# Cross-attention and mixture-of-experts block on one core: GpSimd silent in the choice, batch 1's values moved, thirteen downs as three fp32r products, eight more clips on ScalarE

## Chip, cores and metric

One core of a Trainium2 chip. The metric is the device time of one execution in microseconds, lower is better. The kernel before takes 111.05 us, the median of three runs (110.85 to 111.10).

## What is computed

```python
x = x + xattn(layernorm(x), ctx)          # x: 2 x 512 x 128, ctx: 2 x 32 x 96, 16 heads of 8
n = layernorm(x)
xn = n * rsqrt(mean(n * n) + eps) * norm_scale
logits = xn @ wg + bg                     # 16 experts
vals, idx = top_k(logits, 4)
gate_full = one_hot(idx) weighted with softmax(vals)
h = einsum('th,ehd->etd', xn, w1) + b1    # every expert on every token
a = minimum(h[..., ::2], 7); b = clip(h[..., 1::2], -7, 7)
s = a * sigmoid(1.702 * a) * (b + 1)
y = einsum('eti,eih->eth', s, w2) + b2
out = x + n + einsum('eth,te->th', y, gate_full)
```

The second block gets the normalised n, and adds to it.

## The kernel before, in words

The program is written by hand, engine by engine: each of the five blocks (`sync`, `gpsimd`, `vector`, `scalar`, `tensor`) is an instruction list in a fixed order, with semaphores between them. No scheduler moves anything, so the order in a block is the order in which its engine works, and an instruction that waits holds up all behind it.

**Attention** (0 to 20 us). Both batches are normalised, transposed and projected. `scores`, `shift` (which subtracts a maximum), `exponential`, then per batch the denominators, `values` (TensorE, line 993) and `combine`, which leaves x + attention. The `pr` tiles hold the exponentials.

**Second norm and choice.** `moments_2`, `renormalise`, `transpose_xn`, `high_part` and `low_part` give xn as a pair of fp32r tiles, `xh` + `xlo`. `choose`, `find` and `weigh` (VectorE, lines 582 to 634) take the four best of the 16 logits and write the softmax weights into `gate`. `td` is the difference to the largest logit, `te` its exponential. The gates are transposed and brought to all partitions, for the first three experts by TensorE, for the others through DRAM (`broadcast_gate`, 256 KB each, eight buffers).

**Experts.** A step n (0 to 31) is one expert on one batch of 512 tokens: n = 16 b + e. On TensorE `up(n)` is six fp32r products: three for the odd half of h (bank `HB`) and three for the even half (bank `HA`), high times high, low times high, high times low. `down(n)` is one product in plain fp32, weights `w2_sb`, added up in bank `ACC`, and stands behind `up(n + 3)`. Between them:

- ScalarE: `activate(n)`, the gelu `ge` of the even half (L836).
- `bt`, the clip of the odd half: one instruction on VectorE (`upper`, L640), or, for the n in `ON_SCALAR` (0, 2, 3, 4, 6, 7, 10, 11), two on ScalarE (L845, L848).
- VectorE: `gated(n)`, pg = clip times gate (L653, L657), and `product(n)`, sg = ge times pg (L667). In `step(n)` the order is `upper(n)`, `product(n - 1)`, `gated(n)`.

GpSimd casts and splits what must be there early: `split(e)` writes the low half of w1 (L365), `add_bias` adds a bias to x (L357), `power_12` is a power for the norm, `te` of batch 1.

After step 15 ScalarE copies the sum of batch 0 (L913) and makes the four `base` tiles of batch 1 (L793). At the end `product(31)` and the last down run in two halves of 256 tokens.

## Time and profile before

| | |
|---|---|
| median of three runs | 111.05 us |
| the profiled execution | 111.11 us |
| its span (first to last instruction) | 109.3 us |
| TensorE busy | 102.4 us, 94% of the span |
| VectorE busy | 92.7 us, 85% |
| ScalarE busy | 57.4 us, 53% |
| GpSimd busy | 40.5 us, 37% |
| granted TensorE clock | 1.00 in every stretch |
| chain that ended last | TensorE 70%, VectorE 13%, GpSimd 5%, ScalarE 5% |

The chain of waits is followed back from the last instruction: at each step to what released it. Engines are PE (TensorE), DVE (VectorE), ACT (ScalarE), POOL (GpSimd). A duration overlaps the start of the next instruction on the same engine by some 0.08 us on VectorE, so what an instruction costs its engine is read from the starts. The 1.8 us between span and time lie around the execution.

### The profile page before, as it was taken

Reading aid. Unit: us, or ns where it says so; the run is one execution under the profiler, and the core shown is the slowest. Engines: PE = TensorE matmul, PEld = TensorE weight load, DVE = VectorE, ACT = ScalarE, POOL = GpSimd, SP = SyncE. Lnnn points to the kernel's source line nnn. Section 1 sums busy time; section 2 is a strip of 40 time slices with the busy share of each in tenths; the row PEclk is TensorE's granted clock in tenths of the full one; section 3 lists DMA queues with packets and bytes.
Section 4 is the critical chain, followed back from the end, with each engine's and each line's share of the span. In section 5 each row is a group of like instructions: output and inputs, shape, how many; then the busy total and the mean of one; then the engine's idle time right before and its main releaser. Section 6 shows DMA issues by size and latency. Waiting matters only on the chain.

```text
span 109.3 us, 1521 instructions
## 1 busy us (share of the span) xinstructions
PE 102.4 (94%) x427; PEld 65.1 (60%) x428; DVE 92.7 (85%) x221; ACT 57.4 (53%) x108; POOL 40.5 (37%) x62
## 2 busy tenths in 40 slices
PE   5989999979899999899999999999999999999980
PEld 2563454458284866577666766666667666666640
DVE  0798998997999999478999999988887888888871
ACT  4233685997959581995489624319422532224300
POOL 1474999399479909990450000004000000000000
DMA  3899991000001798403200008995254320000002
GB/s 102 267 223 288 293 332 32 3 0 0 0 0 51 256 316 283 163 33 103 67 0 3 0 20 252 300 286 190 109 197 124 106 64 0 0 0 0 0 0 96
DMA packets 8759, 12.46 MB, mean 114 GB/s; under 512 B 1120, under 2 KB 4240, under 8 KB 8752
## 3 DMA queue, kind: packets, MB, share of 16 engines
q1 hardware_dynamic: 8464, 12.08, 36.0%
q10 hardware_dynamic: 288, 0.30, 0.8%
q8 instruction: 3, 0.05, 0.2%
q14 instruction: 4, 0.03, 0.1%
HBM read 11.79 MB, written 0.59 MB: 113 GB/s over the span
## 4 chain that ended last, share of the span: by engine, by line
PE 70%; DVE 13%; POOL 5%; ACT 5%; issue 4%; DVEq 0%; POOLq 0%; ACTq 0%
PE bank L1149 21%; PE bank L1109 11%; PE bank L1110 10%; PE bank L1113 10%; PE bank L929 4%; POOL w1l L365 3%; PE bank L974 3%; PE bank L962 2%; DVE pg L653 2%; ACT w1h L816 2%; PE bank L953 2%; POOL r L371 1%; PE bank L980 1%; PE bank L1008 1%; PE bank L995 1%
## 5 line engine op out<-in xcount | busy, mean ns | idle before, releaser
L836 ACT ACTIVATE ge<-bank,b_sb 128x512 f32<-128x512 f32 x32 | 21.8, 684 | 27.7 <-PE bank L1113 27.6
L1109 PE MATMUL bank<-xh,w1h 128*128 128x512 f32 x64 | 34.3, 537 | 0.4 <-POOL w1l L365 0.4
L1149 PE MATMUL bank<-sg,w_sb 128*128 128x512 f32 x62 | 31.5, 594 | 0.0
L1110 PE MATMUL bank<-xh,w1l 128*128 128x512 f32 x64 | 25.4, 397 | 0.0
L1113 PE MATMUL bank<-xlo,w1h 128*128 128x512 f32 x64 | 25.3, 396 | 0.0
L667 DVE SCALAR_TENSOR_TENSOR sg<-ge,pg 128x512 f32<-128x512 f32 x31 | 22.4, 723 | 0.3
L640 DVE TENSOR_SCALAR bt<-bank,b1p 128x512 f32<-128x512 f32 x24 | 17.9, 748 | 4.5 <-PE bank L1113 4.5
L1109 PEld LDWEIGHTS bank<-xh,w1h 128*128 128x128 f32 x64 | 12.1, 188 | 8.2 <-DVE bt L640 3.1
L1110 PEld LDWEIGHTS bank<-xh,w1l 128*128 128x128 f32 x64 | 12.1, 189 | 6.5 <-issue 4.8
L657 DVE SCALAR_TENSOR_TENSOR pg<-bt,gates 128x512 f32<-128x512 f32 x23 | 15.7, 683 | 0.0
L1149 PEld LDWEIGHTS bank<-sg,w_sb 128*128 128x128 f32 x62 | 11.5, 188 | 4.3 <-issue 1.4
L1113 PEld LDWEIGHTS bank<-xlo,w1h 128*128 128x128 f32 x64 | 12.0, 188 | 2.9
L365 POOL TENSOR_TENSOR w1l<-w_sb,w1h 128x256 fp32r<-128x256 f32 x16 | 12.5, 814 | 2.0 <-DVE gate L633 1.9
L448 POOL TENSOR_TENSOR o_sb<-sum,baseT 128x512 f32<-128x512 f32 x1 | 1.3, 1285 | 18.3 <-ACT sum L913 18.3
L346 POOL TENSOR_TENSOR mxd<-mx,pk 128x512 fp32r<-128x512 f32 x7 | 7.6, 1111 | 0.4 <-DVE mx L494 0.4
L929 PE MATMUL bank<-warm 128*128 128x512 bf16 x15 | 6.0, 530 | 1.2 <-DVE warm L676 1.2
L653 DVE SCALAR_TENSOR_TENSOR pg<-bt,gates 128x512 f32<-128x512 f32 x6 | 4.1, 687 | 2.6 <-ACT bt L848 2.6
L848 ACT ACTIVATE bt<-bt,two_l 128x512 f32<-128x512 f32 x8 | 5.8, 723 | 0.3
L845 ACT ACTIVATE bt<-bank,lmb 128x512 f32<-128x512 f32 x8 | 5.4, 679 | 0.7 <-PE bank L1113 0.7
L785 ACT ACTIVATE pr<-bank 128x512 f32<-128x512 f32 x8 | 4.3, 598 | 2.6 <-PE bank L974 2.5
L816 ACT CAST w1h<-w_sb 128x256 fp32r<-128x256 f32 x16 | 5.5, 409 | 0.0
L494 DVE TRANSPOSE_TENSOR_REDUCE mx<-bank 128x16 f32<-128x512 f32 x8 | 5.0, 685 | 0.5 <-PE bank L962 0.5
(124 smaller groups left out, 122.9 us busy)
## 6 DMA issues: line engine op xcount, KB each, us to landing
gates<-gate_rows SPq DMA_DIRECT2D x29, 256.0 KB, 4.1
w_sb<-in_w SPq DMA_DIRECT2D x4, 512.0 KB, 5.9
w_sb<-in_w SPq DMA_DIRECT2D x4, 256.0 KB, 6.2
x_sb<-in_x SPq DMA_DIRECT2D x1, 256.0 KB, 3.5
out<-o_sb SPq DMA_DIRECT2D x1, 256.0 KB, 3.5
out<-o_sb SPq DMA_DIRECT2D x2, 128.0 KB, 1.8
cx<-in_ctx ACTq DMA_DIRECT2D x1, 160.0 KB, 3.3
pk<-in_first SPq DMA_DIRECT2D x1, 148.5 KB, 2.9
```

Of the source, the lines that this page charges most:

```text
L346: nc.gpsimd.tensor_tensor(mxd[:, g].rearrange("p (n t) -> p n t", t=SQ), mx[:, b, g].unsqueeze(2).to_broadcast([P, NB, SQ]), par("token_ma ...
L365: nc.gpsimd.tensor_tensor(w1_of(w1l, e), w1_of(w1_sb, e), w1_of(w1h, e).bitcast(FP32), ALU.subtract).then_inc(w1l_made, 1)
L640: nc.vector.tensor_scalar(bt[n % NS][:], HB[n % 2][:], b1p[:, n % E:n % E + 1], LIMIT + 1.0, ALU.add, ALU.min).then_inc(bt_made, 1)
L657: nc.vector.scalar_tensor_tensor(pg[n % 2][:], bt[n % NS][:], 1.0 - LIMIT, weights[:], ALU.max, ALU.mult).then_inc(pg_made, 1)
L667: nc.vector.scalar_tensor_tensor(sg[n % NS][:], ge[n % NS][:], GELU_AT_LIMIT, pg[n % 2][:], ALU.min, ALU.mult).then_inc(sg_made, 1)
L816: nc.scalar.copy(w1_of(w1h, e), w1_of(w1_sb, e)).then_inc(w1h_made, 1)
L836: nc.scalar.activation(ge[n % NS][:], HA[n % 2][:], ACT.Gelu_apprx_sigmoid, bias=b1_sb[:, n % E:n % E + 1]).then_inc(ge_made, 1)
L929: nc.tensor.matmul(bank[at][:], warm[:, 0:P], warm[:], start=True, stop=True)
L1109: nc.tensor.matmul(dst[:], high, xh[:, b], start=True, stop=False)
L1110: nc.tensor.matmul(dst[:], low, xh[:, b], start=False, stop=False)
L1113: nc.tensor.matmul(dst[:], high, xlo[:, b], start=False, stop=True).then_inc(done, 1)
L1149: nc.tensor.matmul(ACC[b][:], w2_sb[:, e], sg[n % NS][:], start=False, stop=last, skip_group_check=True).then_inc(down_done, 1)
```

## The change

- **Downs.** For the steps 16 to 28 (`THREE`) `down(n)` is three fp32r products: high weights with high `sg`, low weights with high `sg`, high weights with low `sg`. ScalarE makes `w2h` (four `high_down`) and, in each step, `sgh` (`high_product(n - 1)`, after `activate(n)`). VectorE makes `w2l` (four `low_down`) and `sgl` (`low_product(n - 2)`, after `product(n - 1)`). There are two buffers of each, freed by the down of two steps earlier. w2h and the others lie where `pr` lay, so `high_down` waits for the last reader of `pr`.
- **Clips.** Steps 17, 19, 20, 22, 23, 25, 26 and 28 (`LATE`) clip on ScalarE, ahead of `activate(n)`. VectorE's `gated(n)` then moves from step n to step n + 1.
- **Values of batch 1** from between `odd_half(2)` and the gates to right behind the denominators of batch 1; `even_half(2)` goes ahead of the gates.
- **GpSimd.** `add_bias(2)` from behind the first four splits to ahead of `power_12(0)`. Gate 0 is cleared by ScalarE, gate 1 by GpSimd after split 11; the b2 instructions wait for the choice.
- **ScalarE.** In front of `choice(0)` only the first half of clip 0. `upper(6)` and `high_down(0)` ahead of the four xn of batch 1, `activate(6)` behind them.
- **TensorE in the front.** `project(0)` ahead of the products for the values; one warm-up less; `add_x(0)` later, `combine(0)` ahead of `shift(6)`.

```diff
@@ -48,7 +48,7 @@
 K = 4
-WARM = (9, 1)
+WARM = 9
 TOP = 8
@@ -80,11 +80,13 @@
 RING = 8
-ON_SCALAR = (0, 2, 3, 4, 6, 7, 10, 11)
+ON_SCALAR = (0, 2, 3, 4, 6, 7, 10, 11, 17, 19, 20, 22, 23, 25, 26, 28)
 ON_VECTOR = tuple(n for n in range(STEPS) if n not in ON_SCALAR)
...
 GH, GH2, GL = SQ, 2 * SQ, 3 * SQ
+LATE = tuple(n for n in ON_SCALAR if n > E)
+THREE = tuple(range(E, STEPS - 3))
 Q = 4
@@ -139,13 +142,20 @@
         xlT = sb("xlT", [D, B, N])
-        qT = sb("qT", [D, B, N])
+        with nc.sbuf_tensor("qT", [D, B, N], FP32) as qT:
+            pass
+        gate = sb("gate", [P, B, T, P])
         mx = sb("mx", [P, B, G, NB])
...
             pass
-        gate = sb("gate", [P, B, T, P])
         gX = sb("gX", [P, B, N], FP32R)
-        pr = sb("pr", [P, B, G, N])
+        o_sb = sb("o_sb", [D, B, N])
+        with nc.sbuf_tensor("pr", [P, B, G, N], FP32) as pr:
+            pass
+        w2h = sb("w2h", [I, len(THREE), D], FP32R)
+        w2l = sb("w2l", [I, len(THREE), D], FP32R)
+        sgh = [sb(f"sgh{s}", [I, N], FP32R) for s in range(2)]
+        sgl = [sb(f"sgl{s}", [I, N], FP32R) for s in range(2)]
         den = sb("den", [P, N])
@@ -409,6 +420,7 @@
                                     ALU.subtract).then_inc(wgl_made, 1)
+            add_bias(2)
             power_12(0)
@@ -416,23 +428,20 @@
                 split(e)
-            add_bias(2)
-            pool.wait_ge(shifted_psum, B * G)
-            for b in range(B):
-                nc.gpsimd.memset(gate[:, b], 0.0).then_inc(gate_set, 1)
+            pool.wait_ge(gate_made, 1)
             pool.wait_ge(b2_in, 48)
...
             pool.wait_ge(b2x_made, 2)
-            pool.wait_ge(gate_made, 1)
             for e in range(4, 7):
...
+            nc.gpsimd.memset(gate[:, 1], 0.0).then_inc(gate_set, 1)
             power_12(2)
@@ -667,11 +676,30 @@
+            def low_down(h):
+                dve.wait_ge(w2h_made, h + 1)
+                at = slice(h * Q, min((h + 1) * Q, len(THREE)))
+                nc.vector.tensor_tensor(w2l[:, at], w2_sb[:, at], w2h[:, at].bitcast(FP32), ALU.subtract
+                                        ).then_inc(w2l_made, 1)
+
+            def low_product(n):
+                i = THREE.index(n)
+                dve.wait_ge(sgh_made, i + 1)
+                if i >= 2:
+                    dve.wait_ge(down_done, THREE[i - 2] + 1)
+                nc.vector.tensor_tensor(sgl[i % 2][:], sg[n % NS][:], sgh[i % 2][:].bitcast(FP32),
+                                        ALU.subtract).then_inc(sgl_made, 1)
+
             def step(n):
...
                     upper(n)
+                if n - 1 in LATE:
+                    gated(n - 1)
                 product(n - 1)
-                gated(n)
+                if n - 2 in THREE:
+                    low_product(n - 2)
+                if n not in LATE:
+                    gated(n)
@@ -721,16 +749,24 @@
             step(5)
+            low_down(0)
             step(6)
...
             step(8)
+            low_down(1)
             choose(1)
...
             weigh(1)
-            for n in range(11, STEPS):
+            step(11)
+            step(12)
+            low_down(2)
+            step(13)
+            step(14)
+            low_down(3)
+            for n in range(15, STEPS):
                 step(n)
@@ -838,20 +874,43 @@
-                i = ON_SCALAR.index(n)
+                below(n)
+                above(n)
+
+            def below(n):
                 act.wait_ge(hb_psum, n + 1)
...
                                      scale=-1.0).then_inc(below_made, 1)
-                act.wait_ge(below_made, i + 1)
+
+            def above(n):
+                act.wait_ge(below_made, ON_SCALAR.index(n) + 1)
                 nc.scalar.activation(bt[n % NS][:], bt[n % NS][:], ACT.Relu, bias=two_l[:], scale=-1.0
...
+            def high_down(h):
+                act.wait_ge(ov_psum, B)
+                act.wait_ge(den_psum, 3)
+                act.wait_ge(w2_in[h], 16)
+                at = slice(h * Q, min((h + 1) * Q, len(THREE)))
+                nc.scalar.copy(w2h[:, at], w2_sb[:, at]).then_inc(w2h_made, 1)
+
+            def high_product(n):
+                i = THREE.index(n)
+                act.wait_ge(sg_made, n + 1)
+                if i >= 2:
+                    act.wait_ge(down_done, THREE[i - 2] + 1)
+                nc.scalar.copy(sgh[i % 2][:], sg[n % NS][:]).then_inc(sgh_made, 1)
+
             def step(n):
+                if n in ON_SCALAR and n > E:
+                    upper(n)
                 activate(n)
-                if n in ON_SCALAR:
+                if n in ON_SCALAR and n < E:
                     upper(n)
+                if n - 1 in THREE:
+                    high_product(n - 1)
@@ -866,6 +925,9 @@
                 high_half(e)
+            act.wait_ge(zero_set, 1)
+            act.wait_ge(scores_psum, B)
+            nc.scalar.copy(gate[:, 0], zero[:].unsqueeze(2).to_broadcast([P, T, P])).then_inc(gate_set, 1)
             exponential(4)
@@ -883,24 +945,32 @@
             act.wait_ge(two_l_set, 1)
-            upper(0)
+            below(0)
             choice(0)
...
             activate(0)
+            above(0)
             activate(1)
...
                 step(n)
+            upper(6)
+            high_down(0)
             renormalise_1(0, 2)
             renormalise_1(2, T)
-            step(6)
+            activate(6)
             high_part(2)
...
             step(8)
-            for n in range(9, 13):
-                step(n)
+            high_down(1)
+            step(9)
+            step(10)
+            high_down(2)
+            step(11)
+            high_down(3)
+            step(12)
             bases(0)
@@ -1145,24 +1215,35 @@
                     pe.wait_ge(w2_in[e // Q], 16)
+                if n in THREE:
+                    i = THREE.index(n)
+                    pe.wait_ge(w2l_made, e // Q + 1)
+                    pe.wait_ge(sgh_made, i + 1)
+                    nc.tensor.matmul(ACC[b][:], w2h[:, e], sgh[i % 2][:], start=False, stop=False,
+                                     skip_group_check=True)
+                    nc.tensor.matmul(ACC[b][:], w2l[:, e], sgh[i % 2][:], start=False, stop=False,
+                                     skip_group_check=True)
+                    pe.wait_ge(sgl_made, i + 1)
+                    nc.tensor.matmul(ACC[b][:], w2h[:, e], sgl[i % 2][:], start=False, stop=False,
+                                     skip_group_check=True).then_inc(down_done, 1)
+                    return
                 pe.wait_ge(sg_made, n + 1)
...
             pe.wait_ge(warm_set, 1)
-            warm_up(WARM[0], 5)
+            warm_up(WARM, 5)
             pe.wait_ge(ctx_in, 16)
...
                              stop=True).then_inc(kv_psum, 1)
+            pe.wait_ge(pk_in, 16)
+            project(0)
             pe.wait_ge(ctx4_made, 1)
...
             last.then_inc(kv_psum, 1)
-            warm_up(WARM[1], 5)
-            pe.wait_ge(pk_in, 16)
-            project(0)
             project(1)
@@ -1178,7 +1259,6 @@
                 shift(n)
-            add_x(0)
             for i in range(2):
@@ -1188,13 +1268,16 @@
             shift(5)
+            add_x(0)
             add_x(1)
+            combine(0)
             shift(6)
-            combine(0)
             shift(7)
...
                 denominator(g)
+            for g in range(G):
+                values(1, g)
             transpose_xn(0)
@@ -1207,12 +1290,9 @@
             up(1)
-            odd_half(2)
-            for g in range(G):
-                values(1, g)
+            up(2)
             spread_gates(0)
             transpose_gates(0)
-            even_half(2)
             up(3)
```

`qT`, `pr` and `o_sb` change their place in SBUF, and there are new semaphores for the new tiles.

VectorE, steps 22 to 24 (numbers are buffers: a step uses `bt`, `ge` and `sg` of number n mod 4, `pg` of n mod 2). Before:

```order
L667 SCALAR_TENSOR_TENSOR sg1<-ge1,pg1 128x512
L657 SCALAR_TENSOR_TENSOR pg0<-bt2,gates6 128x512
L640 TENSOR_SCALAR bt3<-bank3,b1p 128x512
L667 SCALAR_TENSOR_TENSOR sg2<-ge2,pg0 128x512
L657 SCALAR_TENSOR_TENSOR pg1<-bt3,gates7 128x512
L640 TENSOR_SCALAR bt0<-bank2,b1p 128x512
```

Now:

```order
L676 SCALAR_TENSOR_TENSOR sg1<-ge1,pg1 128x512
L690 TENSOR_TENSOR sgl0<-sg0,sgh0 128x512
L662 SCALAR_TENSOR_TENSOR pg0<-bt2,gates6 128x512
L676 SCALAR_TENSOR_TENSOR sg2<-ge2,pg0 128x512
L690 TENSOR_TENSOR sgl1<-sg1,sgh1 128x512
L649 TENSOR_SCALAR bt0<-bank2,b1p 128x512
L662 SCALAR_TENSOR_TENSOR pg1<-bt3,gates7 128x512
L676 SCALAR_TENSOR_TENSOR sg3<-ge3,pg1 128x512
L690 TENSOR_TENSOR sgl0<-sg2,sgh0 128x512
```

The bt of steps 22 and 23 are gone, an sgl stands in each step, and each sg follows the pg that it reads with nothing between.

ScalarE, from the gelu of step 17 to the gelu of step 19. Before:

```order
L836 ACTIVATE ge1<-bank4,b1_sb 128x512
L913 COPY sum0<-bank0 128x512
L836 ACTIVATE ge2<-bank5,b1_sb 128x512
L793 ACTIVATE base<-x1,nmr,r1p 128x128 x4
L836 ACTIVATE ge3<-bank4,b1_sb 128x512
```

Now:

```order
L872 ACTIVATE ge1<-bank4,b1_sb 128x512
L904 CAST sgh0<-sg0 128x512
L983 COPY sum0<-bank0 128x512
L872 ACTIVATE ge2<-bank5,b1_sb 128x512
L904 CAST sgh1<-sg1 128x512
L829 ACTIVATE base<-x1,nmr,r1p 128x128 x4
L884 ACTIVATE bt3<-bank3,lmb 128x512
L889 ACTIVATE bt3<-bt3,two_l 128x512
```

The clip of step 19 stands behind two casts, the sum, a gelu and the four bases.

## Rows read from the trace of the kernel before

**Rows 1.** Window view, us 72 to 107: busy us (count) per engine, granted clock.

```profile
72.00:107.00 35.00, 34.30 (x123) 22.30 (x121) 29.87 (x47) 12.00 (x20) 1.28 (x1) 1.00 0.24 75
```

**Rows 2.** Chain of waits in order of time: start us, us, what.

```profile
89.26 0.86 PE bank L1149 x2
...
91.29 0.23 PE bank L1113
91.53 0.86 PE bank L1149 x2
```

**Rows 3.** Timeline of VectorE, 63 to 66 us: start us, us, instruction.

```profile
63.26 0.68 DVE L667 SCALAR_TENSOR_TENSOR sg<-ge,pg 128x512 f32<-128x512 f32 x1
63.85 0.68 DVE L657 SCALAR_TENSOR_TENSOR pg<-bt,gates 128x512 f32<-128x512 f32 x1
64.46 0.74 DVE L640 TENSOR_SCALAR bt<-bank,b1p 128x512 f32<-128x512 f32 x1
65.12 0.68 DVE L667 SCALAR_TENSOR_TENSOR sg<-ge,pg 128x512 f32<-128x512 f32 x1
```

**Rows 4.** Timeline of VectorE, 12 to 34 us.

```profile
12.62 0.85 DVE L500 TENSOR_TENSOR mxd<-mx,pk 128x512 fp32r<-128x512 f32 x1
...
32.44 0.69 DVE L653 SCALAR_TENSOR_TENSOR pg<-bt,bank 128x512 f32<-128x512 f32 x1
33.23 0.69 DVE L667 SCALAR_TENSOR_TENSOR sg<-ge,pg 128x512 f32<-128x512 f32 x1
```

**Rows 5.** Timeline of TensorE, 20 to 30 us.

```profile
20.68 1.06 PE L988 MATMUL bank<-pr,KEYS 128*32 128x512 f32 x8
...
28.48 1.06 PE L995 MATMUL bank<-pr,VBD 128*32 128x512 f32 x8
```

**Rows 6.** Timeline of GpSimd and VectorE in the two choices.

```profile
25.68 1.31 POOL L357 TENSOR_TENSOR x_sb<-x_sb,row_sb 128x512 f32<-128x512 f32 x1
...
26.00 1.02 DVE L594 TENSOR_TENSOR td<-top 128x16 f32<-128x16 f32 x1
...
53.00 0.17 DVE L594 TENSOR_TENSOR td<-top 128x16 f32<-128x16 f32 x1
```

**Rows 7.** Timeline of TensorE at 46 us and of VectorE at 59 us.

```profile
46.38 0.47 PE L1109 MATMUL bank<-xh,w1h 128*128 128x512 f32 x1 [0.42 <-POOL w1l L365]
...
59.53 0.68 DVE L667 SCALAR_TENSOR_TENSOR sg<-ge,pg 128x512 f32<-128x512 f32 x1
```

**Rows 8.** Waits: engine, line, for whom, us in total, times, longest.

```profile
DVE pg L653 <- ACT bt L848: 2.6, 2, 2.0
```

**Rows 9.** Timeline of ScalarE, 43 to 47 us.

```profile
43.44 1.65 ACT L801 ACTIVATE xl<-x,nmr,r 128x128 f32<-128x128 f32 x4 [2.56 <-POOL nmr L440]
45.00 0.67 ACT L836 ACTIVATE ge<-bank,b_sb 128x512 f32<-128x512 f32 x1
45.57 0.67 ACT L845 ACTIVATE bt<-bank,lmb 128x512 f32<-128x512 f32 x1
46.27 0.72 ACT L848 ACTIVATE bt<-bt,two_l 128x512 f32<-128x512 f32 x1
46.90 0.67 ACT L810 ACTIVATE xh<-bank,pk 128x512 fp32r<-128x512 f32 x1
```

**Rows 10.** Timeline of ScalarE, 15 to 76 us.

```profile
15.65 1.33 ACT L816 CAST w1h<-w_sb 128x256 fp32r<-128x256 f32 x4
...
73.85 0.59 ACT L913 COPY sum<-bank 128x512 f32<-128x512 f32 x1 [2.44 <-PE bank L1149]
...
74.92 1.64 ACT L793 ACTIVATE base<-x,nmr,r1p 128x128 f32<-128x128 f32 x4
```

**Rows 11.** Timeline of VectorE, 103 to 106 us.

```profile
103.46 0.68 DVE L657 SCALAR_TENSOR_TENSOR pg<-bt,gates 128x512 f32<-128x512 f32 x1
104.24 0.76 DVE L740 SCALAR_TENSOR_TENSOR sg<-ge,pg 128x256 f32<-128x256 f32 x2
105.47 0.69 DVE L747 TENSOR_TENSOR sum<-bank,baseT 128x512 f32<-128x512 f32 x1 [0.47 <-PE bank L1149]
```

More of the change, by code:

```diff
@@ L129, in build @@
         half = sb("half", [P, T])
+        zero = sb("zero", [P, 1])
         euler = sb("euler", [P, T, K])
@@ L193, in build @@
         o_most = sum0
-        o_sb = sb("o_sb", [D, B, N])
         warm = sb("warm", [P, N], BF16)
@@ L227, in build @@
         gates_in = [sem(f"gates_in{s}") for s in range(RING)]
-        half_set = sem("half_set"); two_l_set = sem("two_l_set"); warm_set = sem("warm_set")
+        half_set = sem("half_set"); zero_set = sem("zero_set"); two_l_set = sem("two_l_set"); warm_set = sem("warm_set")
         ctx4_made = sem("ctx4_made"); kv_psum = sem("kv_psum");
@@ L261, in build @@
         w1h_made = sem("w1h_made"); w1l_made = sem("w1l_made")
+        w2h_made = sem("w2h_made"); w2l_made = sem("w2l_made"); sgh_made = sem("sgh_made"); sgl_made = sem("sgl_made")
         hb_psum = sem("hb_psum"); ha_psum = sem("ha_psum")
@@ L330, in _ @@
             nc.gpsimd.memset(b2_sb[:], 0.0).then_inc(b2_set, 1)
+            nc.gpsimd.memset(zero[:], 0.0).then_inc(zero_set, 1)
             nc.gpsimd.memset(two_l[:], 2.0 * LIMIT).then_inc(two_l_set, 1)
```

## The prediction

> **What bounds the kernel now.** I read first the chain of waits by engine: TensorE carries by far the largest share of it. In order of time that chain has three kinds of stretch. Up to 25 us it passes from engine to engine, through attention and the second norm. From 25 to 46 us VectorE, GpSimd and ScalarE carry it: the choice of experts for batch 0, then the norm of batch 1. From 46.4 to 105.4 us it is TensorE without a break, and one view by window shows why: in 72 to 107 us TensorE is busy 34.3 of 35 us, VectorE 29.9, ScalarE 12.0, at a granted clock of 1.00 [rows 1]. In that stretch a step of one expert takes 2.27 us, from one down at 89.26 to the next at 91.53: six fp32r products, 0.233 apart, and one fp32 down of 0.86 [rows 2].
>
> VectorE needs three instructions per step there. Their starts count, not their durations, since neighbours overlap: sg to pg 0.60, pg to bt 0.60, bt to sg 0.66, so 1.86 in all [rows 3]. That leaves 0.4 us of slack per step. There is one exception: an sg that reads the pg of the instruction right before it starts 0.79 after it, not 0.60 [rows 4], since it has to wait for the end of that pg. Three such pairs are in the trace (0.79, 0.79, 0.77). In the steady steps of the kernel before a bt lies between the two.
>
> **The change, part by part.** *1. Front.* Project(0) ahead of the products for the values, and one warm-up less: the end of both halves is still set by the four normalised tiles and the copies behind them; 0. Add_x(0) leaves the place ahead of the first denominators, which brings VectorE's inversion about 0.3 forward, but combine(0) now stands before shift(6) and the fourth exponential of batch 1 comes about 0.15 later. The values of batch 1, 0.9 us of TensorE, go from 28.48, where TensorE waited for the gates anyway, to right behind the denominators, which start at 20.68 and take 1.06 [rows 5]. Behind them stands the first transpose of the norm. With the late exponential the values end at some 22.5, and the first xh comes about 0.15 late by my reading. Bounds: 0 and +0.9; taken +0.15. The 0.5 copy that clears gate 0 lies where ScalarE waits for shift(4).
>
> *2. The choice.* GpSimd's add to x_sb starts at 25.68 and takes 1.31. VectorE's td (16 elements) starts beside it and takes 1.02, where the same instruction takes 0.17 in batch 1 [rows 6]. The change puts that add into an idle stretch of GpSimd ahead of power_12(0) and gives the clearing of gate 0 to ScalarE. So td loses 0.85, and the cast behind it about 0.13: -1.0, if te is there. It is: ScalarE now does only the first half of its clip before te. The Trainium skill, SBUF — State Buffer, section "Who interferes with whom", says that a VectorE instruction with two inputs in SBUF blocks against a GpSimd one that reads SBUF; td and the add are such a pair, so by that rule the trace agrees. The same section speaks against low_down(0), which has two inputs in SBUF and runs beside the splits of GpSimd; by the rule it may wait for one of them.
>
> TensorE gains too: values(1) is gone from 28.5 and even_half(2) fills the wait, so it is the down of step 0 that waits for sg, 0.85 earlier than before.
>
> *3. Norm of batch 1.* TensorE idles 0.42 before 46.38 [rows 7]. The odd half of step 8 waits for the clip of step 6, which ScalarE starts only at 45.57, behind the four xn of batch 1 [rows 9]. The change puts that clip ahead of them, where ScalarE had 2.6 us of idle time: -0.4. TensorE would be 1.25 early. VectorE isn't: sg of step 10 starts at 59.53 and ends just before its down [rows 7], and in front of it VectorE now has low_down(0) and (1), 0.6 each, the second right before the choice of batch 1. Its two waits for ScalarE's clips go, 2.6 us together [rows 8], which pays for them even if low_down(0) is held by a split as long as td was by the add. I take TensorE as 1.05 early at that point, and 1.05 early at the down of step 15: its copy on ScalarE, at 73.85 before [rows 10], starts at 72.8. Low_down(2) and (3), 0.8 us, fall where VectorE has slack.
>
> *4. TensorE in batch 1.* Thirteen downs go from 0.86 to 3 x 0.233 = 0.70: 13 x 0.16 = -2.1 if TensorE stays the bound; a step is then 2.10.
>
> *5. ScalarE in batch 1.* It adds thirteen casts and eight clips. A cast of 256 columns takes 0.31 from start to start (four in 1.33 [rows 10]), so one of 512 at most 0.62, and less by the part that doesn't grow with the columns; taken 0.52. A clip takes 0.70 + 0.63, a gelu 0.57 [rows 9]. Sum: 13 x (0.57 + 0.52) + 8 x 1.33 = 24.8, with sum0, bases and base_out about 27.4, again 2.1 per step: nothing is left. The tight place is its start. From 72.8: sum0 0.5, gelu(18) 0.57, cast(17) 0.52, the four bases 1.54 (1.64 [rows 10], of which 0.1 lies under the next instruction), then the two halves of clip 19, 0.70 + 0.72. Clip 19 ends at 77.35. VectorE, whose pg(19) waits for it, has been idle since about 75.9.
>
> *6. VectorE in batch 1.* It gains thirteen sgl and loses eight bt. But the step of a late clip runs pg(n-1), sg(n-1) one behind the other, and where the next step has no bt, the pg of a vector step too meets its sg directly. From pg(19) to pg(31) VectorE has 13 pg, 12 sg and 11 sgl at 0.60 = 21.6, 6 bt at 0.66 = 4.0, and 10 pairs that cost 0.79 - 0.60 = 0.19 more = 1.9: 27.5. An sgl isn't in the trace. Its nearest rows are sg (0.60, all operands in SBUF) and, above, the tensor_tensor that writes fp32r, 0.85 long [rows 3, 4]; I take 0.60, as operand count and size are those of sg. From 77.4 the last pg ends its turn at 104.9. That is 2.2 us per step, above TensorE's 2.10: **VectorE is the bound from step 19 on**, and TensorE's 2.1 us are not collected.
>
> *7. Tail.* The last two sg start 0.79 after pg(31), which was at 103.46 and 104.24 before [rows 11]. Now they start at 105.05, 0.8 later. Half of that is won back, since the sum at 105.47 waited 0.47 for the fp32 downs of TensorE and will follow the sg directly, at 105.85: +0.4, which carries through to the end.
>
> **Sum.** +0.15 - 1.0 - 0.4, given back to -1.05 by VectorE; then +1.45 from the wait for clip 19 and from a VectorE that is fuller than TensorE was: +0.4 against the profiled execution (111.11, which is 0.06 above the median of 111.05). 111.5 us.
>
> **Rivals.** *R1, faster, 109.6.* The sg behind its own pg costs nothing more in batch 1. Place: the ten pairs from step 19; price 10 x 0.19 = 1.9. For it: only three pairs are in the trace, all in the front, with GpSimd at work. Against it: the rows show that sg starts 0.10 after pg has ended, which is what a wait for a result looks like. It decides from about 0.6 us gained on: then the result is under the kernel before. The same sign comes if the bases and casts in front of clip 19 take 1 us less than I sum.
>
> *R2, slower still, 112.6.* Sgl takes 0.70 or more, 0.1 x 11 = 1.1; at the 0.85 of the row it would be 2.75 and 114.2. Against it: the row of 0.85 has a broadcast operand that is read 32 times over, and the sgl has none. The Trainium skill, VectorE: DVE Perf Modes, section on the TRN2 errata, gives a fp32 tensor_tensor of N elements (N+151)/0.96 ns, 0.69 for 512; taken as the time that one occupies VectorE, that would make 112.5. The durations in the rows are 0.68 and overlap by 0.08, so the trace agrees with the duration and not with that price.
>
> *R3, slower, 112.3.* The choice doesn't get shorter, because td was held by something other than the add: 0.85 of the front is missing.
>
> *R4, much faster, 108.2.* VectorE keeps up, TensorE stays the bound: -1.05 - 2.1 and 0.2 lost to waits. It needs both R1 and no wait for clip 19.
>
> **Numbers.** VectorE-bound as summed, 111.5: 0.50, with its own range 110.9 to 112.1. R1 0.25, R2 0.12, R3 0.06, R4 0.07. The range goes from 109.6 to 112.4, which leaves out R4, the edges of R1 and most of R2. No change is within 0.2%, 0.22 us, about what a measurement can tell: of the first case 0.03 lie below and 0.17 inside. Faster: 0.03 + 0.23 of R1 + 0.07 = 0.33. Same: 0.17 + 0.02 = 0.19. Slower: 0.48.
>
> **What would show it.** td at 0.17 in batch 0 and the first down about 0.85 us early; no idle time of TensorE before up(8); VectorE idle before pg(19), then without a gap to the end, and sg 0.79 behind pg; TensorE waiting before the third product of a down. Wrong if VectorE still has gaps in 80 to 100 us, if sg follows its pg by 0.60, or if sgl takes more than 0.65 from start to start.

## The result, and the profile after

The changed kernel takes 112.19 us, the median of four runs (112.09 to 112.52), the kernel before on the same chip 111.03. The ratio is 1.0100, with an interval of 1.0067 to 1.0133: **slower by 1.2 us**. The forecast was 111.5, slower, with a range from 109.6 to 112.4. The sign, the range and the mechanism that decides in batch 1 came out as forecast. Four terms ahead of it did not, and they partly cancel, so that the number is inside the range in part by luck.

First the window of [rows 1] again, now after the change: busy us (count) of PE, PEld, DVE, ACT, POOL, and the granted clock.

```profile
72.00:107.00 35.00, 33.29 (x133) 23.71 (x132) 33.41 (x52) 26.88 (x47) 1.66 (x1) 1.00 0.24 75
```

TensorE now has 1.7 us of gaps where it had 0.7, VectorE is as full as TensorE, ScalarE works 26.9 us instead of 12.0, and the clock is the same 1.00. Two engines are nearly full; the window alone doesn't say which waits for which.

The timeline of VectorE after the change does: start us, us, instruction, and in brackets the idle time before it with what ended it.

```profile
26.70 0.17 DVE L603 TENSOR_TENSOR td<-top 128x16 f32<-128x16 f32 x1
...
32.15 0.69 DVE L662 SCALAR_TENSOR_TENSOR pg<-bt,bank 128x512 f32<-128x512 f32 x1
32.94 0.96 DVE L676 SCALAR_TENSOR_TENSOR sg<-ge,pg 128x512 f32<-128x512 f32 x1
...
44.02 1.23 DVE L682 TENSOR_TENSOR w2l<-w_sb,w2h 128x512 fp32r<-128x512 f32 x1
45.17 1.22 DVE L676 SCALAR_TENSOR_TENSOR sg<-ge,pg 128x512 f32<-128x512 f32 x1
46.30 1.22 DVE L662 SCALAR_TENSOR_TENSOR pg<-bt,gates 128x512 f32<-128x512 f32 x1
47.45 0.74 DVE L587 SCALAR_TENSOR_TENSOR xlo<-bank,pk,xh 128x512 fp32r<-128x512 f32 x1
...
74.65 1.79 DVE L666 SCALAR_TENSOR_TENSOR pg<-bt,gates 128x512 f32<-128x512 f32 x1
...
77.14 0.68 DVE L690 TENSOR_TENSOR sgl<-sg,sgh 128x512 fp32r<-128x512 f32 x1
78.23 0.69 DVE L662 SCALAR_TENSOR_TENSOR pg<-bt,gates 128x512 f32<-128x512 f32 x1 [0.41 <-ACT bt L889]
79.01 0.69 DVE L676 SCALAR_TENSOR_TENSOR sg<-ge,pg 128x512 f32<-128x512 f32 x1
79.62 0.69 DVE L690 TENSOR_TENSOR sgl<-sg,sgh 128x512 fp32r<-128x512 f32 x1
80.22 0.75 DVE L649 TENSOR_SCALAR bt<-bank,b1p 128x512 f32<-128x512 f32 x1
...
86.84 0.74 DVE L649 TENSOR_SCALAR bt<-bank,b1p 128x512 f32<-128x512 f32 x1
...
105.06 0.68 DVE L666 SCALAR_TENSOR_TENSOR pg<-bt,gates 128x512 f32<-128x512 f32 x1
105.83 0.76 DVE L776 SCALAR_TENSOR_TENSOR sg<-ge,pg 128x256 f32<-128x256 f32 x2
106.51 0.68 DVE L783 TENSOR_TENSOR sum<-bank,baseT 128x512 f32<-128x512 f32 x1
```

From top to bottom: td takes 0.17 (1.02 in [rows 6]). In the middle three instructions in a row, with two inputs in SBUF each, take 1.22 instead of 0.68, while GpSimd splits weights beside them. Below, pg(18) takes 1.79 beside GpSimd's output add, pg(19) waits 0.41 for the clip of step 19, and from there VectorE has no gap until the end: pg(19) to pg(31) is 26.8 us. The sg starts 0.78 after its pg, the sgl 0.60 after it. Three steps take 6.62 (80.22 to 86.84), 2.21 each, against 2.27 before. The last sg starts at 105.83, where 105.05 was forecast; it was at 104.24 [rows 11].

What GpSimd does beside them, four splits and the output add:

```profile
43.55 4.57 POOL L376 TENSOR_TENSOR w1l<-w_sb,w1h 128x256 fp32r<-128x256 f32 x4
...
74.22 1.66 POOL L457 TENSOR_TENSOR o_sb<-sum,baseT 128x512 f32<-128x512 f32 x1 [18.22 <-ACT sum L983]
```

The timeline of ScalarE after the change, 73 to 78 us:

```profile
73.56 0.59 ACT L983 COPY sum<-bank 128x512 f32<-128x512 f32 x1 [1.29 <-PE bank L1231]
74.04 0.69 ACT L872 ACTIVATE ge<-bank,b_sb 128x512 f32<-128x512 f32 x1
74.62 0.62 ACT L904 CAST sgh<-sg 128x512 fp32r<-128x512 f32 x1
75.13 1.66 ACT L829 ACTIVATE base<-x,nmr,r1p 128x128 f32<-128x128 f32 x4
76.69 0.68 ACT L884 ACTIVATE bt<-bank,lmb 128x512 f32<-128x512 f32 x1
77.40 0.72 ACT L889 ACTIVATE bt<-bt,two_l 128x512 f32<-128x512 f32 x1
```

From the start of sum0 to the end of the clip of step 19 it is 4.56 us; worked out were 4.55. But sum0 starts at 73.56, not at 72.8.

TensorE shows the other side of it, in the waits of the three-product downs and of the last ones. Its timeline after, with the down of step 0 in the first line:

```profile
34.05 1.10 PE L1231 MATMUL bank<-sg,w_sb 128*128 128x512 f32 x2 [0.60 <-DVE sg L676]
...
77.88 0.51 PE L1227 MATMUL bank<-sgl,w2h 128*128 128x512 f32 x1 [0.41 <-DVE sgl L690]
...
83.00 0.50 PE L1227 MATMUL bank<-sgl,w2h 128*128 128x512 f32 x1 [0.29 <-DVE sgl L690]
...
100.87 0.49 PE L1227 MATMUL bank<-sgl,w2h 128*128 128x512 f32 x1 [0.20 <-DVE sgl L690]
...
105.19 1.12 PE L1231 MATMUL bank<-sg,w_sb 128*128 128x512 f32 x2 [0.51 <-DVE sg L676]
```

The third product of a down waits for sgl at the start and again towards the end. In between, from 85.64 to 93.99, five downs run without a wait: a step of TensorE takes 2.09 there and one of VectorE 2.21, so VectorE, which has no gap, is waited for again at 96.24. The first down was forecast about 0.85 early. It starts 8.31 after lgb(0), the logits of batch 0 on VectorE, instead of 9.03, but at 34.05 instead of 34.07 on the clock: the late first stretch takes its 0.72 back.

Where the loss and the gain lie is best seen by cutting every profile at three instructions: the lgb of batch 0, the lgb of batch 1, and sum0 on ScalarE. The last row ends at VectorE's o_sb, 106.20 before. All starts come from the timelines.

| stretch, us | before | after | forecast, difference | measured |
|---|---|---|---|---|
| start to lgb(0) | 25.04 | 25.74 | +0.15 | +0.70 |
| lgb(0) to lgb(1) | 27.01 | 26.06 | } -1.2 | -0.95 |
| lgb(1) to sum0 | 21.80 | 21.76 | | -0.04 |
| sum0 to o_sb | 32.35 | 33.67 | +1.45 | +1.32 |

### The profile page after: what moved, and what is told of

It reads as the page before. It is cut to its first block and busy times, and to the rows that moved or that the text cites. A ratio compares the mean times of both kernels' runs of the same rounds, so it can differ in the third digit from the quotient of the medians.

```text
span 110.4 us, 1637 instructions
## 1 busy us (share of the span) xinstructions
PE 101.9 (92%) x440; PEld 66.8 (61%) x440; DVE 98.8 (90%) x230; ACT 76.2 (69%) x142; POOL 42.3 (38%) x62
## 5 line engine op out<-in xcount | busy, mean ns | idle before, releaser
L1179 PE MATMUL bank<-xh,w1h 128*128 128x512 f32 x64 | 29.7, 464 | 0.3 <-ACT ge L872 0.2
L1231 PE MATMUL bank<-sg,w_sb 128*128 128x512 f32 x36 | 18.7, 600 | 1.2 <-DVE sg L676 1.1
L884 ACT ACTIVATE bt<-bank,lmb 128x512 f32<-128x512 f32 x16 | 10.9, 684 | 2.4 <-PE bank L1183 2.4
L649 DVE TENSOR_SCALAR bt<-bank,b1p 128x512 f32<-128x512 f32 x16 | 11.9, 743 | 0.5 <-PE bank L1183 0.5
L889 ACT ACTIVATE bt<-bt,two_l 128x512 f32<-128x512 f32 x16 | 11.6, 723 | 0.5
L666 DVE SCALAR_TENSOR_TENSOR pg<-bt,gates 128x512 f32<-128x512 f32 x15 | 11.3, 756 | 0.0
L662 DVE SCALAR_TENSOR_TENSOR pg<-bt,gates 128x512 f32<-128x512 f32 x14 | 10.6, 760 | 0.4 <-ACT bt L889 0.4
L904 ACT CAST sgh<-sg 128x512 fp32r<-128x512 f32 x13 | 8.0, 612 | 1.8 <-DVE sg L676 1.7
L1231 PEld LDWEIGHTS bank<-sg,w_sb 128*128 128x128 f32 x36 | 6.6, 189 | 4.1 <-DVE sg L676 1.9
L690 DVE TENSOR_TENSOR sgl<-sg,sgh 128x512 fp32r<-128x512 f32 x13 | 8.9, 683 | 0.0
L1227 PE MATMUL bank<-sgl,w2h 128*128 128x512 f32 x13 | 5.8, 443 | 1.1 <-DVE sgl L690 0.9
```

Source lines behind the costliest of these rows:

```text
L649: nc.vector.tensor_scalar(bt[n % NS][:], HB[n % 2][:], b1p[:, n % E:n % E + 1], LIMIT + 1.0, ALU.add, ALU.min).then_inc(bt_made, 1)
L662: nc.vector.scalar_tensor_tensor(pg[n % 2][:], bt[n % NS][:], 1.0 - LIMIT, weights[:], ALU.add, ALU.mult).then_inc(pg_made, 1)
L666: nc.vector.scalar_tensor_tensor(pg[n % 2][:], bt[n % NS][:], 1.0 - LIMIT, weights[:], ALU.max, ALU.mult).then_inc(pg_made, 1)
L884: nc.scalar.activation(bt[n % NS][:], HB[n % 2][:], ACT.Relu, bias=lmb[:, n % E:n % E + 1], scale=-1.0).then_inc(below_made, 1)
L889: nc.scalar.activation(bt[n % NS][:], bt[n % NS][:], ACT.Relu, bias=two_l[:], scale=-1.0).then_inc(above_made, 1)
L1179: nc.tensor.matmul(dst[:], high, xh[:, b], start=True, stop=False)
```

## The experiments

Each ran several times beside the kernel before, which took 111.09 to 111.17 us in these three groups and 111.03 beside the change. "Front" is the part of the change ahead of batch 1.

| label | us | ratio and interval | the four stretches |
|---|---|---|---|
| the change | 112.19 | 1.0100 (1.0067 to 1.0133) | 25.74, 26.06, 21.76, 33.67 |
| e1_front_only | 110.0 | 0.9894 (0.9869 to 0.9919) | 25.74, 25.44, 21.76, 32.20 |
| e2_sgl_first | 112.43 | 1.0107 (1.0082 to 1.0131) | 26.10, 26.05, 21.77, 34.03 |
| e3_values_back | 111.65 | 1.0041 (1.0020 to 1.0062) | 25.46, 26.08, 21.76, 33.67 |
| e4_low_down_late | 111.87 | 1.0060 (1.0040 to 1.0080) | 25.68, 25.44, 22.14, 33.67 |
| e5_bases_later | 113.25 | 1.0197 (1.0177 to 1.0217) | 25.67, 26.05, 21.75, 34.44 |
| e6_three_only | 113.46 | 1.0218 (1.0197 to 1.0240) | 25.73, 26.07, 21.76, 34.84 |
| e7_late_only | 109.97 | 0.9892 (0.9875 to 0.9909) | 25.95, 25.42, 21.77, 32.20 |
| e8_front_values | 109.56 | 0.9858 (0.9839 to 0.9877) | 25.54, 25.45, 21.76, 32.20 |
| e9_six | 108.52 | 0.9751 (0.9724 to 0.9779) | 25.18, 25.46, 21.75, 31.22 |
| e10_four | 108.89 | 0.9787 (0.9757 to 0.9818) | 25.27, 25.45, 21.76, 31.53 |
| e11_gpsimd_back | 110.01 | 0.9890 (0.9862 to 0.9919) | 25.12, 25.96, 21.76, 32.21 |
| e12_clip6_back | 110.60 | 0.9938 (0.9914 to 0.9963) | 25.20, 26.48, 21.77, 32.22 |

The first stretch differs by up to 0.4 between profiles with the same instructions in it. The others repeat to a few hundredths.

### Front and batch 1 apart

**e1_front_only** keeps the front and takes the downs and clips of batch 1 from the kernel before:

```diff
-ON_SCALAR = (0, 2, 3, 4, 6, 7, 10, 11, 17, 19, 20, 22, 23, 25, 26, 28)
+ON_SCALAR = (0, 2, 3, 4, 6, 7, 10, 11)
-THREE = tuple(range(E, STEPS - 3))
+THREE = ()
...
-            low_down(0)
...
-            high_down(0)
```

> All of the change but the three products and the late clips: downs of batch 1 stay fp32, their clips on VectorE, no w2h, w2l, sgh, sgl. The changed kernel runs 0.29 ahead of the one before at the copy of batch 0's sum (73.56 against 73.85) with three w2l in front of it. Theory A (the front is worth 0.3 or a little more, the 1.4 lost lie in batch 1): 110.4 to 110.8. Rival B (the front is what costs): 111.1 or more.

110.0: the front gains 1.2 us, more than either theory expected. So all that batch 1 adds, with the preparation of its weights, costs 2.2 us (112.19 against 110.0), where TensorE alone would have gained 2.1.

**e7_late_only** has the eight late clips on ScalarE, but `THREE = ()` and no weights to split.

> Eight clips of batch 1 on ScalarE, downs in fp32, no casts and no differences. VectorE needs 1.2 to 1.9 per step against TensorE's 2.27. Theory A (the clips alone are harmless): the time of the front alone, 109.9 to 110.2. Rival B (a late pg in the step behind holds up sg and so the downs): more than 110.5.

109.97, the time of the front alone. The clips cost and gain nothing as long as TensorE is the bound: VectorE is then busy 25.4 of 33 us (72 to 105) and TensorE 33.0.

**e6_three_only** has the thirteen downs and no late clip (the diff's first two lines alone).

> The thirteen downs stay three products, but the clips of batch 1 all stay on VectorE. ScalarE has slack, and VectorE has bt, sg, sgl and pg in every step: 0.66 + 3 x 0.60 = 2.46. Theory A (VectorE's sum of starts is the bound): 13 steps at 2.46 against TensorE's 2.27 before, less the slack at the start: 112.6 to 113.6, no gaps on VectorE, no sg behind its own pg. Rival B (what costs in the changed kernel is the loop through ScalarE, not VectorE's work): under 112.0.

113.46. The timeline of VectorE in this run:

```profile
78.51 0.68 DVE L676 SCALAR_TENSOR_TENSOR sg<-ge,pg 128x512 f32<-128x512 f32 x1
79.11 0.68 DVE L690 TENSOR_TENSOR sgl<-sg,sgh 128x512 fp32r<-128x512 f32 x1
79.71 0.68 DVE L666 SCALAR_TENSOR_TENSOR pg<-bt,gates 128x512 f32<-128x512 f32 x1
80.31 0.74 DVE L649 TENSOR_SCALAR bt<-bank,b1p 128x512 f32<-128x512 f32 x1
80.97 0.68 DVE L676 SCALAR_TENSOR_TENSOR sg<-ge,pg 128x512 f32<-128x512 f32 x1
```

A step is 2.46, exactly 3 x 0.60 + 0.66, and VectorE has no gap (33.0 of 33 us), while ScalarE waits 12.4 us for sg. Here the sum of VectorE's starts is the bound and nothing else. The late clips take 8 x 0.66 = 5.3 from VectorE and give some 1.8 of it back in pairs, but the whole change is only 1.3 faster than this run. Behind step 19 the account closes: six clips are 3.96, less 1.8 for ten pairs is 2.2, and from pg(19) to pg(31) it is 28.96 here and 26.83 in the change, 2.13 less. The rest is lost ahead of step 19: pg(19) starts at 77.24 here and at 78.23 in the change, where pg(18) is held by GpSimd's output add (it takes 1.79) and pg(19) waits for the clip.

**e2_sgl_first** breaks the pairs: the sgl goes between pg(n-1) and sg(n-1).

```diff
+                if n - 2 in THREE:
+                    low_product(n - 2)
                 product(n - 1)
-                if n - 2 in THREE:
-                    low_product(n - 2)
```

> In VectorE's step sgl(n - 2) goes between pg(n - 1) and sg(n - 1), so that no sg meets its own pg. Theory A (VectorE is the bound from step 19 on and each pair costs 0.17): ten pairs, -1.7, 110.4 to 110.8; sg starts 0.60 behind sgl. Rival B (another wait, of TensorE or ScalarE, takes the place): less than 0.5 gained, gaps on VectorE.

112.43, within the interval of the change. Every sg now starts 0.60 after the sgl, and yet three steps take 6.87 instead of 6.62. A row of VectorE and one of ScalarE in this run:

```profile
86.47 0.69 DVE L690 TENSOR_TENSOR sgl<-sg,sgh 128x512 fp32r<-128x512 f32 x1 [0.32 <-ACT sgh L904]
```

```profile
83.38 0.62 ACT L904 CAST sgh<-sg 128x512 fp32r<-128x512 f32 x1 [0.80 <-DVE sg L676]
```

The cast waits for sg, and sgl for the cast. Ahead of sg, the sgl stands in the way of what the cast needs, and a loop between the two engines takes the place of the pair. The 0.19 of a pair is a real cost, but this order doesn't save it.

**e5_bases_later** takes the four bases from ahead of the clip of step 19 to behind step 21.

```diff
-            step(18)
-            bases(1)
-            for n in range(19, 24):
+            for n in range(18, 22):
+                step(n)
+            bases(1)
+            for n in range(22, 24):
```

> ScalarE makes the four bases of batch 1 behind step 21 instead of ahead of the clip of step 19. In the changed kernel VectorE waits 0.41 for that clip, and pg(18) in front of it takes 1.79 beside GpSimd's add to o_sb. Theory A (the hand-over between the batches costs, through ScalarE): the clip comes 1.55 earlier, VectorE stops waiting and 0.4 to 0.6 is gained, no more since pg(18) stays held by the add: 111.6 to 111.8. Rival B (the loop of casts and clips between ScalarE and VectorE takes the bases' 1.55 wherever they stand): within 0.2 of 112.2, or slower.

113.25, the last stretch is 0.8 longer. The wait ahead of pg(19) is gone, and a longer one stands ahead of pg(22), in VectorE's timeline of this run:

```profile
85.41 0.69 DVE L662 SCALAR_TENSOR_TENSOR pg<-bt,gates 128x512 f32<-128x512 f32 x1 [1.05 <-ACT bt L889]
```

At neither of the two places tried do ScalarE's 1.5 us of bases come for nothing; other places were not tried. At step 18 they at least lie beside a VectorE that GpSimd's output add holds as well.

### The front, term by term

**e3_values_back** is the change with the values of batch 1 where they were, between `odd_half(2)` and the gates; **e8_front_values** is e1 with the same edit.

```diff
-            for g in range(G):
-                values(1, g)
             transpose_xn(0)
...
-            up(2)
+            odd_half(2)
+            for g in range(G):
+                values(1, g)
             spread_gates(0)
             transpose_gates(0)
+            even_half(2)
```

> Only the values of batch 1 return to between the odd half of step 2 and the gates. Theory A (they delay the second norm by 0.5): the first logits come at 25.2 instead of 25.7, the copy of batch 0's sum 0.3 to 0.5 earlier, and the time falls by as much: 111.7 to 111.9. Rival B (the down of step 0 waits for VectorE, and GpSimd's splits take the gain back there): the time stays within 0.2 of 112.2.

> The front alone, with the values of batch 1 back between the odd half of step 2 and the gates. If the values' place costs the same there as in the whole (-0.5 of time in e3, -0.26 at the copy of the sum), 109.5 to 109.8. If the front alone is bound by something else there, 110.0.

111.65 and 109.56: 0.54 and 0.44 faster than the change and than e1. The intervals of e8 and e1 just overlap, so I go by the profiles. The first stretch is 25.80 on average in the seven profiles with the values moved, 25.30 in the six with them back, with no profile of one group inside the other (25.67 and more, 25.54 and less), and the other stretches are equal. TensorE in the profile after shows why:

```profile
21.14 1.06 PE L1058 MATMUL bank<-pr,KEYS 128*32 128x512 f32 x8 [0.50 <-ACT pr L821]
22.02 1.04 PE L1065 MATMUL bank<-pr,VBD 128*32 128x512 f32 x8
23.00 0.44 PE L1100 MATMUL bank<-pk,xl 128*128 128x128 f32 x2
```

The denominators start 0.46 later than in [rows 5], since the last exponential comes late. The values stand behind them, and the first transpose of the norm starts at 23.00, where its input has been ready for long. ScalarE's first xh, 22.75 before, starts at 23.53 and waits for exactly this.

**e11_gpsimd_back** is e8 with GpSimd no longer silent in the choice.

```diff
-            add_bias(2)
             power_12(0)
...
-            pool.wait_ge(gate_made, 1)
+            add_bias(2)
+            pool.wait_ge(shifted_psum, B * G)
+            for b in range(B):
+                nc.gpsimd.memset(gate[:, b], 0.0).then_inc(gate_set, 1)
...
+            pool.wait_ge(gate_made, 1)
...
-            nc.gpsimd.memset(gate[:, 1], 0.0).then_inc(gate_set, 1)
...
-            nc.scalar.copy(gate[:, 0], zero[:].unsqueeze(2).to_broadcast([P, T, P])).then_inc(gate_set, 1)
```

> The kernel of 109.56 us with GpSimd no longer silent in the choice: its add of x and both gate clears stand again behind its first four splits, b2x ahead of the wait for the gates, and ScalarE no longer clears gate 0. Theory A (the choice's td copy at 0.17 instead of 1.02 is the gain, and reaches the end): 0.8 to 1.0 more, 110.4 to 110.6. Theory B (what td gains is given back, since GpSimd's splits then start later and stand beside VectorE's first products and batch 1's norm): within 0.3 of 109.6.

110.01, 0.45 slower than e8, between the two theories; here too the intervals just overlap, and the second stretch, 25.96 against 25.45, is the surer figure. td is back at 0.86, and the gate is ready 5.11 us after lgb(0) instead of 4.28: 0.83, as forecast. Only 0.51 of it is left at lgb(1), because the silence has a price. GpSimd waits 4 us for the choice, its splits start later, and they then stand beside other instructions of VectorE. With the silence sg(0) takes 0.97 (0.69 here) and pg(3) 1.22 (0.68 here); without it sg(1) takes 1.12 (0.77 with it). Measured from lgb(0), the lead of 0.83 is 0.56 behind sg(0) and 0.36 behind pg(3).

**e12_clip6_back** is e8 with the whole `step(6)` of ScalarE behind the four xn of batch 1.

```diff
-            upper(6)
...
-            activate(6)
+            step(6)
```

> The kernel of 109.56 us with step 6's clip again behind the four products of batch 1's norm on ScalarE, as in the kernel before. Theory A (TensorE's wait of 0.42 ahead of up(8) comes back and reaches the end): 0.4 to 0.6 more, 110.0 to 110.2. Theory B (that wait is hidden by a later one): 109.6.

110.60, 1.04 slower than e8: more than both theories. VectorE's pg(6) waits 2.03 for the clip, and xh, which stands behind the clip on ScalarE, comes 1.05 later, measured from lgb(0). ScalarE and TensorE in this run, TensorE at the same place in the profile after, and the row ahead of the 46.38 of [rows 7] in the kernel before:

```profile
45.20 0.67 ACT L880 ACTIVATE bt<-bank,lmb 128x512 f32<-128x512 f32 x1
```

```profile
44.83 0.60 PE L1091 MATMUL bank<-pk,xl 128*128 128x128 f32 x4
46.01 0.47 PE L1170 MATMUL bank<-xh,w1h 128*128 128x512 f32 x1 [0.58 <-POOL w1l L376]
```

```profile
45.37 0.60 PE L1100 MATMUL bank<-pk,xl 128*128 128x128 f32 x4
45.73 0.47 PE L1179 MATMUL bank<-xh,w1h 128*128 128x512 f32 x1
```

```profile
45.36 0.60 PE L1030 MATMUL bank<-pk,xl 128*128 128x128 f32 x4
```

The bracket names a w1l, but GpSimd had split the weights of this expert by 39.75. The product also waits for the first half of the clip of step 6, which ends at 45.87, 0.14 ahead of it. From start to start it is 1.18 against 0.36, so the wait costs 0.82, although 0.58 stands in the bracket: a matmul without a wait starts 0.24 before the end of the four ahead of it.

**e4_low_down_late** moves the first two `low_down` from behind steps 5 and 8 to behind steps 11 and 12, and the third from behind step 12 to behind step 13.

```diff
             step(5)
-            low_down(0)
...
-            low_down(1)
             choose(1)
...
+            low_down(0)
             step(12)
+            low_down(1)
+            step(13)
             low_down(2)
-            step(13)
```

> The four w2l stand on VectorE behind the steps 11 to 14, where GpSimd is idle, instead of behind 5, 8, 12 and 14. Theory A (in front of step 6 a w2l costs 1.15 beside GpSimd's splits, and the next sg and pg too): VectorE's choice of batch 1 comes 0.6 to 1.5 earlier, the sum's copy 0.3 to 0.6 earlier, and the time is 111.6 to 111.9. Rival B (TensorE, not VectorE, sets the pace up to step 15): within 0.2 of 112.2.

111.87. lgb(1) comes 0.62 sooner, and 0.38 of it is lost again before sum0, 21.76 to 22.14, where VectorE now has them all at once. A net 0.24 is left in the stretches; the intervals of the two kernels overlap, so the total is not settled by the times. How much room VectorE had for them is seen in e1, which makes no w2l at all:

```profile
45.16 1.22 DVE L662 SCALAR_TENSOR_TENSOR pg<-bt,gates 128x512 f32<-128x512 f32 x1
46.73 0.75 DVE L587 SCALAR_TENSOR_TENSOR xlo<-bank,pk,xh 128x512 fp32r<-128x512 f32 x1 [0.35 <-ACT xh L842]
...
48.71 0.69 DVE L662 SCALAR_TENSOR_TENSOR pg<-bt,gates 128x512 f32<-128x512 f32 x1 [0.49 <-ACT bt L885]
```

The waits of 2.03 and 0.53 in the kernel before are 0.35 and 0.49 here, and pg(6) is held by a split with or without a w2l ahead of it. The two w2l take 1.15 and 0.60 from start to start in the change, and lgb(1) comes 0.62 later for it.

### Fewer downs

The 0.16 us per down is lost only because VectorE has no room for thirteen sgl. In e8 it has 2.27 - 1.86 = 0.4 per step, and an sgl costs 0.60. So every second step can have one: VectorE then needs 5 x 0.60 + 2 x 0.66 = 4.32 per two steps, TensorE 2 x 2.27 - 0.16 = 4.37. No clip has to move, so no pair arises, and nothing waits for ScalarE at step 19. The weights of six experts are split instead of thirteen, on VectorE behind the steps 12 and 14. e10 has four downs, those of steps 18, 21, 24 and 27.

```diff
-THREE = tuple(range(E, STEPS - 3))
+THREE = (17, 19, 21, 23, 25, 27)
...
-            low_down(2)
+            low_down(0)
...
             step(14)
+            low_down(1)
```

> The front with the values moved back (the kernel of the run before, 109.56 us), and now six of batch 1's downs (steps 17, 19, 21, 23, 25, 27) as three fp32r products, every second one, with the clips all on ScalarE but the eight of before, so VectorE gets one rounding and one remainder more for each of the six. Theory A (the three products save TensorE 0.16 us each, and pay as long as VectorE's starts in two steps, worked out at 4.32 us, stay below TensorE's 4.37): 6 x 0.16 = 1.0 less, 108.6 to 108.9. Theory B (VectorE is the bound as soon as any down in two has the extra remainder, or the third product waits for it each time): 109.5 or more.

> As the kernel with six, but four downs only (steps 18, 21, 24, 27), every third one. Theory A: 4 x 0.16 = 0.64 less than 109.56, 108.9 to 109.1, a little behind the kernel with six. Theory B: 109.5 or more; if four gains and six does not, VectorE's room ends between one in three and one in two.

108.52 and 108.89: 0.975 and 0.979 of the kernel before. The last stretch shrinks by 0.98 with six and by 0.67 with four, which is 6 x 0.16 and 4 x 0.16. Both times lie just under the ranges of theory A. Their intervals overlap, so that six is better than four is shown by the stretches only. VectorE with six:

```profile
91.70 0.67 DVE L678 SCALAR_TENSOR_TENSOR sg<-ge,pg 128x512 f32<-128x512 f32 x1
92.30 0.68 DVE L692 TENSOR_TENSOR sgl<-sg,sgh 128x512 fp32r<-128x512 f32 x1
92.90 0.68 DVE L668 SCALAR_TENSOR_TENSOR pg<-bt,gates 128x512 f32<-128x512 f32 x1
93.50 0.74 DVE L651 TENSOR_SCALAR bt<-bank,b1p 128x512 f32<-128x512 f32 x1
94.16 0.67 DVE L678 SCALAR_TENSOR_TENSOR sg<-ge,pg 128x512 f32<-128x512 f32 x1
94.76 0.68 DVE L668 SCALAR_TENSOR_TENSOR pg<-bt,gates 128x512 f32<-128x512 f32 x1
95.36 0.74 DVE L651 TENSOR_SCALAR bt<-bank,b1p 128x512 f32<-128x512 f32 x1
96.03 0.68 DVE L678 SCALAR_TENSOR_TENSOR sg<-ge,pg 128x512 f32<-128x512 f32 x1
```

Two steps take 4.33 without a gap, and TensorE's fp32 downs start at 91.42 and 95.76, 4.34 apart. The two engines are level, so by this count one in two is the most that the order holds; more than six without late clips wasn't tried.

## Why the prediction came out as it did

1. **Front, +0.15: mis-sized, +0.70.** I had the values end at 22.5 and taken the late exponential as 0.15. The denominators came 0.46 later, and the first transpose 1.0 later. Moving the values costs 0.5 by itself (e3, e8). About 0.2 is left; it is within the 0.4 by which this stretch differs between profiles.
2. **Choice, -1.0: right where it stands, too large at the end.** td fell to 0.17, so R3 is excluded, and the gate was ready 4.28 after lgb(0) instead of 5.27, 0.99 sooner. In e11, where td takes 0.86, it is 0.83, and of this only 0.51 reached lgb(1). The rule of the Trainium skill (SBUF — State Buffer, "Who interferes with whom") that I used for td holds as well for sg(0) and pg(3) beside the splits, and there I had not applied it. The rows agree, 0.97 and 1.22 against 0.69 and 0.68. GpSimd's work was moved, not removed: silence in one place put it beside VectorE in another.
3. **Norm of batch 1, -0.4: too small, -1.03 (e12).** I took the bracket of [rows 7] for the cost. From start to start (45.36 to 46.38) it is 1.02 in the kernel before against 0.36, so the wait is 0.66 on TensorE, and the clip also held xh back. Terms 2 and 3 together are -1.54, and e8 against the kernel before is -1.56 (27.01 to 25.45): the sum I gave, -1.4, was near by luck, from two terms that were off to either side.
4. **low_down beside the splits: 0.2 net, measured 0.62.** I let two waits of VectorE, 2.6 together, pay for it. But I had spent them already: the earlier clip of term 3 takes most of them away, and in e1 0.35 and 0.49 are left. That the first w2l would be held by a split was foreseen, and it was (1.23). After that sum0 is at 73.56 and not at 72.8.
5. **ScalarE ahead of the clip of step 19: 4.55, measured 4.56.** VectorE's wait for it, forecast as 1.5, is 0.41. GpSimd's output add, which the prediction doesn't name, holds pg(18) for 1.1 of it; the clip still ends last, so this costs nothing more.
6. **VectorE from there: 27.5, measured 27.4** (26.83 and a last turn of 0.60). Pairs 0.78, sgl 0.60, so R1 and R2 are both excluded. The Trainium skill, VectorE: DVE Perf Modes, section on the TRN2 errata, has (N+151)/0.96 ns for a fp32 tensor_tensor, 0.69 us for 512. With that as the price of each sgl R2 would have come; an sgl lasts 0.68 and the next instruction starts after 0.60, so the trace agrees with it as a duration and not as a price.
7. **Tail: 0.4 to be won back, measured 0.55.** From the last sg to the sum it was 1.23 [rows 11], and is 0.68: the sum follows the sg directly, as forecast.

Terms 1, 2 and 4 were 0.55, 0.5 and 0.4 too hopeful, term 3 was 0.6 too cautious, and the late stretch 0.1 too cautious. Together that is 0.7, the distance from 111.5 to 112.19. So terms 5 to 7 were right by their mechanism, and the total stays inside the range by a cancellation: 112.19 lies just above the 110.9 to 112.1 that I gave this case by itself, and without the error of term 3 it would have been 112.8, outside the whole range. The stretches add up to 1.03, and the two profiled executions are 1.04 apart (111.11 and 112.15); the rest of the 1.16 between the medians is their distance from these two executions.

## What to carry to other kernels

When work is moved from a bound engine to one that is nearly full, count how often the other has room, and give it that many pieces: here six of thirteen gain 1.0 us over the front alone, and all thirteen, with eight clips moved to make room for them, lose 1.5 in the same stretch. Sum the receiving engine by its starts, with dependent neighbours at their own price, and do it for the combination that repeats (two or three steps), not for one. An instruction that is no longer held by another engine's memory traffic gains what its row says only there; ask what that other engine will now stand beside. And an idle stretch can pay for new work only once: when one part of a change removes the wait, another part can't fill it.

## What the hardware showed

- A VectorE instruction with two inputs in SBUF took 1.22 instead of 0.68 beside a GpSimd split of 128x256, and 1.79 beside GpSimd's add of 128x512 (1.66). Three in a row were each held once (44.02, 45.17, 46.30). GpSimd pays too: a split took 0.93 on average after the change and 0.81 before (16 each). The pg(0) at 32.15, which reads a bank, took 0.69 beside the same splits.
- On VectorE an independent neighbour starts 0.08 before the end of the one ahead, and an sg that reads the pg ahead of it 0.09 after it: 0.60 against 0.77 to 0.79 from start to start, in fifteen of the sixteen pairs of the profile after (in the other the pg itself was held).
- The idle time printed ahead of a matmul understates a wait by what neighbours overlap without one: 0.24 behind the four transposes of e12, and 0.17 ahead of the third product at 77.88 (0.81 from start to start instead of 0.23, with 0.41 in the bracket).
- A ScalarE cast of 128x512 to fp32r lasts 0.61 and the next starts after 0.51, against 0.57 for a gelu.
